# Patch stage of a vision tower: from three float32r products a column to 21 float32 products of 128 rows

**Trace summary.** One profiled execution on the slowest core, in us unless ns is written; L12 is line 12 of the kernel. 1 busy time (PEld: TensorE's weight loads), 2 busy tenths in 40 slices (PEclk: granted clock), 3 DMA queues, 4 the chain that ended last, 5 costly groups with the idle time before them and its releaser, 6 DMA issues.

```text
span 561.7 us, 6268 instructions
## 1 busy us (share of the span) xinstructions
PE 412.9 (74%) x1925; PEld 308.9 (55%) x1925; DVE 456.7 (81%) x656; ACT 356.1 (63%) x411; POOL 138.5 (25%) x181
## 2 busy tenths in 40 slices
PE   2457776777687778687766655988549889999994
PEld 1335453555465556555443333988537566677653
DVE  5459996999799998999888784325699989999996
ACT  2289996999799979999398887002224634443431
POOL 8000000000000000050204320002663446676565
PEclk9869998999989998999888775999959989999999
DMA  7969465727574666637300000477000000000001
GB/s 246 230 178 240 111 195 156 200 77 195 147 198 127 173 170 177 192 158 142 49 1 1 1 0 1 76 121 105 4 0 1 2 19 20 15 5 20 20 19 40
DMA packets 78096, 53.76 MB, mean 96 GB/s; under 512 B 29254, under 2 KB 77078, under 8 KB 77846
## 3 DMA queue, kind: packets, MB, share of 16 engines
q1 hardware_dynamic: 77126, 52.92, 37.2%
q10 hardware_dynamic: 944, 0.53, 0.3%
HBM read 51.11 MB, written 5.47 MB: 101 GB/s over the span
## 4 chain that ended last, share of the span: by engine, by line
DVE 35%; ACT 18%; SPq 17%; PE 14%; issue 9%; DMA 5%; POOL 1%; DVEq 0%; POOLq 0%; ACTq 0%
SPq L247 15%; DVE ring_lo L1266 12%; ACT ring_hi L1141 8%; DVE arena L788 8%; PE ps L1551 5%; ACT arena L1187 5%; DMA arena<-in_x_dram 3%; ACT ring_hi L1130 3%; PE ps L954 2%; DVE arena L1352 2%; SPq L270 2%; DMA arena<-toeplitz_copies 2%; PE ps L956 1%; PE ps L955 1%; PE ps L1459 1%
## 5 line engine op out<-in xcount | busy, mean ns | idle before, releaser
L1266 DVE TENSOR_TENSOR ring_lo<-arena,ring_hi 84x2048 fp32r<-84x2048 f32 x56 | 214.2, 3861 | 30.3 <-ACT ring_hi L1141 16.3
L1141 ACT ACTIVATE ring_hi<-arena 84x2048 fp32r<-84x2048 f32 x42 | 161.0, 3897 | 19.0 <-DMA arena<-in_x_dram 11.7
L1459 PE MATMUL ps<-ring_lo,w_hi 128*128 128x512 f32 x224 | 68.1, 426 | 52.3 <-DVE ring_lo L1266 52.3
L1453 PE MATMUL ps<-ring_hi,w_hi 128*128 128x512 f32 x224 | 91.6, 409 | 18.5 <-ACT ring_hi L1130 12.4
L1453 PE MATMUL ps<-ring_hi,w_lo 128*128 128x512 f32 x224 | 90.7, 405 | 0.0
L1459 PEld LDWEIGHTS ps<-ring_lo,w_hi 128*128 128x128 f32 x224 | 38.3, 190 | 81.2 <-DVE ring_lo L1266 76.1
L788 DVE COPY_PREDICATED arena<-arena,ps 128x512 f32<-128x512 int32 x99 | 72.2, 734 | 7.5 <-ACT arena L618 0.7
L954 PE MATMUL ps<-w_hi,ring_hi 128*128 128x512 f32 x132 | 59.5, 451 | 7.5 <-DVE arena L788 7.5
L1065 POOL MEMSET arena<- 64x1024 f32 x8 | 7.3, 950 | 229.9 <-DVE ring_lo L1266 229.9
L1453 PEld LDWEIGHTS ps<-ring_hi,w_hi 128*128 128x128 f32 x224 | 44.2, 197 | 30.7 <-ACT ring_hi L1130 13.4
L1130 ACT ACTIVATE ring_hi<-arena 84x2048 fp32r<-84x2048 f32 x14 | 54.2, 3917 | 10.8 <-DMA arena<-in_x_dram 9.2
(11 more groups left out here) (172 smaller groups left out, 590.7 us busy)
## 6 DMA issues: line engine op xcount, KB each, us to landing
arena<-in_x_dram SPq DMA_DIRECT2D x192, 196.0 KB
arena<-toeplitz_copies SPq DMA_DIRECT2D x48, 128.0 KB, 3.9
toeplitz_copies<-toeplitz_rows SPq DMA_DIRECT2D x1, 3072.0 KB
out_dram<-h SPq DMA_DIRECT2D x14, 128.0 KB, 2.4
arena<-in_L_tok_W_dram SPq DMA_DIRECT2D x1, 1176.0 KB, 6.4
con<-in_constants_dram SPq DMA_DIRECT2D x1, 297.5 KB, 3.2
arena<-in_L_attn_W_proj_dram ACTq DMA_DIRECT2D x1, 256.0 KB, 6.6
arena<-in_L_attn_W_filt_dram ACTq DMA_DIRECT2D x1, 192.0 KB, 6.9
```

The costliest lines, as they stand in the source:

```text
L1141: act.activation(hi_chunk[0:ROWS, r], x_chunk[0:ROWS, u, :, k * CK:(k + 1) * CK], ACT.Copy).then_inc(high_parts_ready, 1)
L1266: dve.tensor_tensor(lo_chunk[0:ROWS, r], x_chunk[0:ROWS, u, :, k * CK:(k + 1) * CK], hi_chunk[0:ROWS, r].bitcast(F32), ALU.subtract).then_ ...
L1453: ins = pe.matmul(ps[:, u, :], w[:, a:a + HID], ring_hi[:, r, j * GT:(j + 1) * GT], start=(k == 0 and j == 0 and w is w_hi), stop=False)
L1459: ins = pe.matmul(ps[:, u, :], w_hi[:, a:a + HID], ring_lo[:, r, j * GT:(j + 1) * GT], start=False, stop=(k == NCK - 1 and j == CK - 1))
```

**Starting point.**

| what | value |
|---|---|
| median of 3 runs | 564.19 us |
| profiled execution: own time / span | 563.67 us / 561.7 us |
| PE busy | 412.9 us, 74% |
| DVE busy | 456.7 us, 81% |
| ACT busy | 356.1 us, 63% |
| chain that ended last | DVE 35%, ACT 18%, SyncE's queue 17%, PE 14%, issue 9%, DMA 5% |

**Computes.**

```python
patches = X.reshape(B, C, 8, 28, 8, 28)
patches = patches.transpose(0, 2, 4, 1, 3, 5).reshape(B, 64, C * 28 * 28)
tokens = jnp.einsum('bpi,hi->bph', patches, W) + b        # W: 128 x 2352
tokens = jnp.concatenate([cls, tokens], axis=1)
h = tokens * pos_embed[None, :, :]
h = h + attention(layernorm(h))
h = h + experts(layernorm(h))
```

**Modification.** The products are made in plain float32, so that there are no high and low parts. Of the 28 columns, 21 ("mains") are copied by VectorE to partitions 0 to 83 as before, three columns a piece, seven pieces a group. The other seven columns ("extras", one a piece) are cut into three parts of 32, 32 and 20 rows, which go under the three mains of the piece, at partition 96; ScalarE copies the extras of five pieces and VectorE those of pieces 2 and 5. Each piece is three products of 128 rows, 21 a group. The ring has four slots. Groups 0 and 7 are worked through as two halves of 256 tokens, with a semaphore for each half's loads. The weights are laid out to match, and the high and low parts of the projection's and the experts' weights have arrays of their own; the experts' split is made between groups 6 and 7, not after group 7.

```diff
+PQ = 3
+NPC = PATCH // CK
+MAIN = PQ * NPC
+X0 = 3 * P // 4
+RING = 4
+HT = GT // 2
+UNITS = [(g, a, b) for g in range(NG) for a, b in (((0, HT), (HT, GT)) if g in (0, NG - 1) else ((0, GT),))]
...
-        ring_hi = sb("ring_hi", [P, 2, CK * GT], F32R)
-        ring_lo = sb("ring_lo", [P, 2, CK * GT], F32R)
+        ring = sb("ring", [P, RING, PQ, GT])
+        w_patch = sb("w_patch", [P, NPC, PQ, HID])
...
+        def main_columns(g, t0, t1, p):
+            return x_chunk[0:ROWS, g % 2, t0:t1, p * PQ:(p + 1) * PQ]
+        def ring_columns(n, w):
+            return ring[0:ROWS, n % RING, :, 0:w].rearrange("p q t -> p t q")
+        def extra(eng_copy, n, g, t0, t1, p, ready):
+            for q in range(PQ):
+                a, r = q * (P // 4), chunk_rows(q)
+                ins = eng_copy(ring[X0:X0 + r, n % RING, q, 0:t1 - t0], x_chunk[a:a + r, g % 2, t0:t1, MAIN + p])
+            ins.then_inc(ready, 1)
...
+            for g in range(2, NG):
+                copied = units_until(g - 2) * NPC
+                sp.wait_ge(mains_ready, copied)
...
+                load_images(sp, g, g % 2)
...
-                    act.activation(hi_chunk[0:ROWS, n % 2], x_chunk[0:ROWS, u, :, k * CK:(k + 1) * CK], ACT.Copy
-                                   ).then_inc(high_parts_ready, 1)
+                    if n >= RING:
+                        act.wait_ge(pieces_used, n - RING + 1)
+                    extra(copy, n, g, t0, t1, p, extras_by_scalar)
+                if g == NG - 2:
+                    expert_weights_high_parts()
...
-                dve.tensor_tensor(lo_chunk[0:ROWS, r], x_chunk[0:ROWS, u, :, k * CK:(k + 1) * CK],
-                                  hi_chunk[0:ROWS, r].bitcast(F32), ALU.subtract).then_inc(low_parts_ready, 1)
+                    if n >= RING:
+                        dve.wait_ge(pieces_used, n - RING + 1)
+                    dve.tensor_copy(ring_columns(n, t1 - t0), main_columns(g, t0, t1, p)).then_inc(mains_ready, 1)
+                    if by_vector_too(p):
+                        extra(dve.tensor_copy, n, g, t0, t1, p, extras_by_vector)
+                    if g and p == 2 and t0 == 0:
+                        tokens(g - 1, (g - 1) % 2)
+                if g == NG - 2:
+                    expert_weights_low_parts()
+            tokens(NG - 1, 1)
...
-                            for w in (w_hi, w_lo):
-                                a = (k * CK + j) * HID
-                                ins = pe.matmul(ps[:, u, :], w[:, a:a + HID], ring_hi[:, r, j * GT:(j + 1) * GT],
-                                                start=(k == 0 and j == 0 and w is w_hi), stop=False)
...
-                            ins = pe.matmul(ps[:, u, :], w_hi[:, a:a + HID], ring_lo[:, r, j * GT:(j + 1) * GT],
-                                            start=False, stop=(k == NCK - 1 and j == CK - 1))
+                    for q in range(PQ):
+                        ins = pe.matmul(ps[:, g % 2, t0:t1], w_patch[:, p, q], ring[:, n % RING, q, 0:t1 - t0],
+                                        start=(p == 0 and q == 0), stop=(p == NPC - 1 and q == PQ - 1))
+                    ins.then_inc(pieces_used, 1)
```

More of the change, by code:

```diff
@@ L113, in build @@
         arena = sb("arena", [P, 2 * XG + E * HID + HID])
-        ring_hi = sb("ring_hi", [P, 2, CK * GT], F32R)
-        ring_lo = sb("ring_lo", [P, 2, CK * GT], F32R)
-        w_hi = sb("w_hi", [P, PATCH * HID + 4 * HID], F32R)
-        w_lo = sb("w_lo", [P, PATCH * HID + 4 * HID], F32R)
+        ring = sb("ring", [P, RING, PQ, GT])
+        w_patch = sb("w_patch", [P, NPC, PQ, HID])
+        ring_hi = sb("ring_hi", [P, 2, GT + P], F32R)
+        ring_lo = sb("ring_lo", [P, 2, GT + P], F32R)
+        w_hi = sb("w_hi", [P, E * HID + E + 4 * HID], F32R)
+        w_lo = sb("w_lo", [P, E * HID + E + 4 * HID], F32R)
         h = sb("h", [P, NT * HID])
@@ L133, in build @@
         b_col, ct_col, p0_col, hc_col, eps_col = (cols[:, i:i + 1] for i in range(5))
-        WP0 = PATCH * HID
+        WP0 = E * HID + E
         x_raw = arena[:, 0:2 * XG].rearrange("p (s n) -> p s n", s=2)
@@ L187, in build @@
         expert_weights_loaded = sem("expert_weights_loaded")
-        images_loaded = [sem("images_loaded_even"), sem("images_loaded_odd")]
+        images_loaded = [[sem(f"images_loaded_{slot}_{half}") for half in range(2)] for slot in range(2)]
         rings_zeroed = sem("rings_zeroed")
@@ L194, in build @@
         patch_weights_turned = sem("patch_weights_turned")
-        patch_weights_high = sem("patch_weights_high")
-        patch_weights_low = sem("patch_weights_low")
+        patch_weights_by_scalar = sem("patch_weights_by_scalar")
+        patch_weights_by_vector = sem("patch_weights_by_vector")
         toeplitz_rows_stored = sem("toeplitz_rows_stored")
         toeplitz_copies_stored = sem("toeplitz_copies_stored")
[L199 to L202, removed]
+        mains_ready = sem("mains_ready")
+        extras_by_scalar = sem("extras_by_scalar")
+        extras_by_vector = sem("extras_by_vector")
+        pieces_used = sem("pieces_used")
         tokens_ready = sem("tokens_ready")
@@ L241, in build, with turned_columns @@
         CLS_BANK = PR_BANKS[3]
+        w_columns = w_patch[:].rearrange("p m q f -> p (m q) f")
+        def turned_columns(b):
+            return ps[:, b % WT_BANKS, :].rearrange("p (k f) -> p k f", f=HID)
         def load_images(eng, g, slot):
@@ L248, in load_images @@
                         x_raw[c:ROWS:C, slot, i * XI:(i + 1) * XI].rearrange("p (h w) -> p h w", h=NP),
-                        x_src[g * GI + i, c]).then_inc(images_loaded[slot], 16)
-        X_LOADED = GI * C * 16
+                        x_src[g * GI + i, c]).then_inc(images_loaded[slot][2 * i // GI], 16)
+        X_LOADED = GI // 2 * C * 16
         def banks_of(n):
@@ L280, in build, with chunk_rows, by_vector_too, units_until @@
         x_chunk = x_raw.rearrange("p s (t j) -> p s t j", j=PATCH)
-        hi_chunk = ring_hi[:].rearrange("p r (j t) -> p r t j", j=CK)
-        lo_chunk = ring_lo[:].rearrange("p r (j t) -> p r t j", j=CK)
+        def chunk_rows(q):
+            return min(P // 4, ROWS - q * (P // 4))
+        def by_vector_too(p):
+            return p in (2, 5)
+        def units_until(g):
+            return sum(unit[0] <= g for unit in UNITS)
+        def wait_for_images(eng, g, t0, t1):
+            for half in range(t0 // HT, t1 // HT):
+                eng.wait_ge(images_loaded[g % 2][half], (g // 2 + 1) * X_LOADED)
+        def main_columns(g, t0, t1, p):
[7 more added lines that the diff above has]
+            ins.then_inc(ready, 1)
+        def extras_before(n, vector):
+            v = sum(by_vector_too(m % NPC) for m in range(n))
+            return v if vector else n - v
         h_b = h[:, 0:NG * GT].rearrange("p (n t) -> p n t", t=GT)
@@ L288, in build @@
         EW_BANKS = [2, 3, 4, 7]
+        SW0 = 2 * ST * TOK
         def by_vector(n, k):
@@ L301, in tokens_of @@
             return h_b[:, n - 1] if n else h_cls
-        LAST = NG * NCK
         bs = stat[:, 0:30].rearrange("p (k n) -> p k n", n=6)
@@ L1023, in _ @@
             sp.wait_ge(prepared_by_tensor, T_F0)
-            sp.wait_ge(patch_weights_low, NCK)
+            sp.wait_ge(patch_weights_by_scalar, 3)
+            sp.wait_ge(patch_weights_by_vector, 3 + 2 * PQ)
             sp.wait_ge(toeplitz_rows_stored, 16)
@@ L1030, in _ @@
                          ).then_inc(expert_weights_loaded, 16)
[L1031 to L1035, removed]
+            for g in range(2, NG):
+                copied = units_until(g - 2) * NPC
+                sp.wait_ge(mains_ready, copied)
+                sp.wait_ge(extras_by_scalar, extras_before(copied, False))
+                sp.wait_ge(extras_by_vector, extras_before(copied, True))
+                load_images(sp, g, g % 2)
             sp.dma_start(
@@ L1055, in _ @@
         def _(pool):
[L1057 to L1060, removed]
+            pool.memset(w_patch[HV:P], 0.0).then_inc(rings_zeroed, 1)
+            for r in range(RING):
+                pool.memset(ring[HV:P, r], 0.0).then_inc(rings_zeroed, 1)
             def zero_slot(q, half):
@@ L1066, in zero_slot @@
                             ).then_inc(toeplitz_blocks_zeroed, 1)
-            pool.wait_ge(rings_zeroed, 6)
-            pool.wait_ge(low_parts_ready, (NG - 1) * NCK)
+            pool.wait_ge(rings_zeroed, 1 + RING)
+            copied = units_until(NG - 2) * NPC
+            pool.wait_ge(mains_ready, copied)
+            pool.wait_ge(extras_by_scalar, extras_before(copied, False))
+            pool.wait_ge(extras_by_vector, extras_before(copied, True))
             for half in (1, 0):
@@ L1106, in _ @@
             act.activation(cols[:, 5:6], eps_col, ACT.Sqrt)
-            act.wait_ge(rings_zeroed, 6)
-            for b in range(NCK):
+            act.wait_ge(rings_zeroed, 1)
+            for b in (0, 2, 4):
                 act.wait_ge(patch_weights_turned, b + 1)
```

(102 more changed lines are left out.)

**Estimate beforehand.** The prediction took a buffer's load-and-copy cycle as the bound, with shorter copies: group 0 some 10 us sooner, two cycles and the last two groups 5 us each, 30 us, less about 5 given back: 540 us, between 518 and 562.

**After the run.** New time over old: 0.8941, so faster.

The changed kernel takes 503.6 us (503.41 to 506.74), the kernel before on the same chip 563.81 us: a ratio of 0.8941, with a 95% interval of 0.8893 to 0.899.

The account below looks back on a forecast made before the run.

Parts of the forecast that it names:

- the forecast's 25: Whole kernel: 30 us saved and about 5 us given back, so 25 us less, 540 us.
- What bounds the stage before: Patch stage, kernel before: 28.8 us of load and 32.1 us of copies make 60.9 us for two groups.
- The price of the copy: VectorE's copies: 1.89 ns an element, put down to scattered writing; 2.9 us a piece, about 27 us a group instead of 32.
- The length of a load: Image loads of the patch stage: 28.8 us for a group's 24 issues and landing, in the chain of waits before.
- What sets the stage after: Patch stage after: VectorE's copies, about 27 us a group; ScalarE's short copies, 9 to 15 us, beside it, products under it.
- the 24 issues would bound the stage, near 510: Patch stage, alternative: copies near 1.1 ns an element leave the load issues as bound, near 510 us; no separate chance given.
- The first group's early start: Group 0, by halves: starts near 24 instead of 30.15 and ends some 10 us sooner.
- The forecast's deduction for group 1's load: Group 1's load hardly moves; with the doubled number of small instructions it gives back about 5 us.
- The products: Float32 products of a group: 1.1 us each, 21 of them at most 23 us, under the copies.
- The small terms: Small instructions and group 1's load give back about 5 us; the expert weights' split only moves from tail into stage.
- both missed figures: Patch stage: 2.9 us for VectorE's piece of 1536 elements, and 28.8 us for a group's load.
- the forecast's terms: Buffer cycle for two groups: 60.9 us before; two buffer cycles shrink by 5 us each.

**Why the prediction was wrong.**

The main cause of the 60 us is that the copies became so short that the image loads stopped waiting for buffers (the waits of the issuing queue fell from 28.7 to 4.9 us), while each load also became quicker to issue. Each of these was worth about 22 us: with VectorE's copy made on two operands the changed kernel took 525.7 us, with register instructions ahead of each load again 525.2 us, and with both 547.8 us, against 503.6. With both put back the kernel was still 15.5 us faster than the one before (563.3 us): that much is left of the forecast's 25.

- **What bounds the stage before: right.** The forecast took a buffer's cycle of 28.8 us of load and 32.1 us of copies as the bound. Writing out the loads in the old kernel, which shortens only the load's issue, gave 8.3 us (554.6 against 562.9), so the load was on the path. That it gave no more shows that the copies were close behind.
- **The price of the copy: wrong.** The forecast took 1.89 ns an element from VectorE's old subtract, put it down to the scattered writing alone, and reckoned 2.9 us for a piece of 1536 elements and 27 us a group. The plain copy took 1641 ns, 1.07 ns an element, and a group, with its short copies and the token step, 7 x 1.64 + 6 x 0.62 + 0.75 = 16.0 us on VectorE. With the copy made as an operation on two operands (their maximum), the same columns read and written, the piece took 2902 ns. So scattering alone does not set that price; the operation on two operands costs nearly double. The Trainium skill, page "VectorE: DVE Perf Modes", section "The perf-mode tier table (the rule you actually need)", has float32 copies inside SBUF at up to two elements a cycle and operations on two tensors at one. This case agrees in the ratio, 2902 to 1641 ns, or 1.77 to 0.94 ns for each further element (from the pieces of 768: 1539 and 918 ns). It does not agree in the rate: the page's table has 2293 and 1227 ns for 2048 elements, 1.12 and 0.60 ns each, against 1.89 and 1.07 here. ScalarE's scattered write, which the forecast used as support, was a different engine's price.
- **The length of a load: wrong.** The forecast kept 28.8 us for a group's load, of which the issues were 24 x 1.02 us. It overlooked that the change replaces the loop over groups by loads written out, which takes two register instructions of 37 and 38 ns from each of 144 loads and brings the spacing to 0.85 us. The loads of six groups went through in 128.9 us; with the register instructions back they took 150.2 us.
- **What sets the stage after: the sum had the wrong limit.** With 16 us on VectorE, 15 x 1.2 = 18 us on ScalarE (the forecast had 9 to 15 us for these short copies) and 19.4 us on TensorE a group, the 20.5 us of the queue comes last. The forecast did name this outcome ("the 24 issues would bound the stage, near 510"), but set the low end at 518 and so left it outside the range.
- **The first group's early start: half right.** By halves it did start at 22.25 and its copies were done near 41 instead of 62, twice the 10 us reckoned, but nearly nothing of it reached the end. Group 1 lands at 56.1 either way, because its loads are issued only once a small store has landed, from 30.77 on. Without the halves the kernel took 504.8 us, 1.2 more. The forecast's deduction for group 1's load pointed the right way.
- **The products: right in size, wrong in place.** At most 23 us a group were allowed, under the copies of 27 us; 19.4 were measured, but that is above VectorE's 16 and within about 1 us a group of the loads.
- **The small terms: open.** The 5 us given back for small instructions and for group 1's load, and the earlier split of the expert weights, were not tried by themselves.

With both missed figures put back the kernel took 547.8 us, 8 above the forecast of 540, and its buffer cycle for two groups was 55.1 us, where the forecast's terms give 60.9 - 5 = 56. That kernel also makes ScalarE's last three copies of a group wait for VectorE's last piece, which by its timeline is worth up to 3.4 us of such a cycle and 10 us in all. So the two terms hold the miss, to within what that wait leaves uncertain.

Whether the loads are now held by the queue's issue alone or also by the DMA engines, which moved about 225 GB/s at a mean busy share of 0.87 to 0.98 from 40 to 190 us, stays open: fewer and larger loads were not tried.

**What to carry to other kernels.**

Take an engine's price from a row of the same operation, with the same number of tensor operands, and not only of the same access pattern. When a change shortens one side of a load-and-copy cycle, work out the floor of the other side as well, and put that floor inside the range. Read a diff for loops that are written out: two short register instructions ahead of each DMA were worth 8 us here while the copies were close behind the loads, and 22 us once the issuing queue set the pace.

**What the runs showed of the hardware.**

- A load with addresses from registers is issued every 1.02 us, one with constant addresses every 0.85 us, though the DMA instruction itself stays near 810 to 820 ns. The two register instructions themselves take 75 ns; the rest is an estimate: a load of group 1 took 20.47 / 24 = 0.853 us, which leaves a gap of 0.043 us behind its instruction of 0.810, and with such a gap behind each of three 822 + 37 + 38 + 3 x 43 = 1026 ns. Three loops of one round each, whose addresses stay constant, cost nothing that can be seen (503.46 against 503.6 us).
- Reading every 28th element, ScalarE took 1181 ns for 512 elements on 32 partitions, where a contiguous 512 took it 619 ns before the change. VectorE copies the same shape in 625 ns. The Trainium skill, page "SBUF — State Buffer", section "Door 1: The DMA port swizzle (why `[64,N]` ≈ `[32,N]`)", tells of lines of 16 bytes and a penalty for each access to a new one. ScalarE's rows agree in kind; no run here varied the stride.
- VectorE's plain copy and GpSimd's memset got in each other's way, VectorE's two-operand form and the memset did not. GpSimd's memset of 64 x 1024 elements beside group 7's copies (ns: least, median, most), first in the kernel after, then in the changed kernel with the copy on two operands:

```profile
L1112 POOL MEMSET arena<- x8: 947/1022/2938, 186.3 to 195.0; 64x1024 f32 x8
```

```profile
L1112 POOL MEMSET arena<- x8: 942/945/947, 204.4 to 210.7; 64x1024 f32 x8
```

  In the same stretch of the kernel after, VectorE's small copies of 32 x 256 took 1.0 us each, and 0.4 us once the memsets were over:

```profile
192.09 3.09 DVE L321 COPY ring<-arena 32x256 f32<-32x256 f32 x3
...
198.21 1.18 DVE L321 COPY ring<-arena 32x256 f32<-32x256 f32 x3
```
